# Five small loads change from the SP queue to the ScalarE queue, and every engine's block order is rewritten

**Profile.** One profiled execution on the slowest core, in us unless ns is written; L12 is line 12 of the kernel. 1 busy time (PEld: TensorE's weight loads), 2 busy tenths in 40 slices (PEclk: granted clock), 3 DMA queues, 4 the chain that ended last, 5 costly groups with the idle time before them and its releaser, 6 DMA issues.

```text
span 2789.3 us, 62848 instructions
## 1 busy us (share of the span) xinstructions
PE 2655.1 (95%) x24004; PEld 2261.6 (81%) x24004; DVE 1758.8 (63%) x3463; ACT 1535.0 (55%) x2637; POOL 966.1 (35%) x954
## 2 busy tenths in 40 slices
PE   7999999999479999999999999999999999999997
PEld 6999999999456878888787787888778778878876
DVE  2444444443455877787676787777767667767753
ACT  3444444443235656666665666666656566666662
POOL 3334333432112333433333333343333233333333
PEclk9999999999668999999999999999999999999998
DMA  6243433310534445545545645554555654555431
GB/s 182 89 128 105 139 113 118 98 53 9 154 77 95 114 103 115 122 106 113 130 118 142 131 105 112 118 123 106 129 122 130 140 116 109 111 111 121 104 82 34
DMA packets 326714, 308.69 MB, mean 111 GB/s; under 512 B 130320, under 2 KB 252608, under 8 KB 326416
## 3 DMA queue, kind: packets, MB, share of 16 engines
q1 hardware_dynamic: 316336, 279.10, 42.5%
q10 hardware_dynamic: 10080, 25.57, 3.0%
HBM read 118.89 MB, written 51.93 MB: 61 GB/s over the span
## 4 chain that ended last, share of the span: by engine, by line
PE 48%; SPq 11%; DMA 7%; DVE 4%; issue 3%; ACT 1%; POOL 0%; POOLq 0%; DVEq 0%; ACTq 0%
PE gbank L2630 7%; PE obank L2554 6%; SPq L1609 6%; PE obank L2469 5%; DMA qc_cat<-qc_hl 5%; PE score L2570 4%; PE score L2520 3%; PE obank L2601 3%; PE score L2534 3%; PE gbank L2484 3%; PE gbank L2469 2%; PE gbank L2476 2%; PE score L2584 2%; PE gbank L2460 2%; DVE m_a L2234 2%
## 5 line engine op out<-in xcount | busy, mean ns | idle before, releaser
L1956 ACT ACTIVATE p_f<-score 128x1024 f32<-128x1024 f32 (+1 forms) x576 | 563.0, 1023 | 237.1 <-PE score L2534 203.6
L2234 DVE TENSOR_REDUCE m_a<-score 128x4 f32<-128x1024 f32 x384 | 459.4, 1218 | 102.3 <-PE score L2520 102.2
L1906 POOL TENSOR_TENSOR h_c<-h_f,h_c 128x512 fp32r<-128x512 f32 x192 | 246.9, 1286 | 367.3 <-DVE h_c L2301 364.1
L2630 PE MATMUL gbank<-w_down,h_c 128*128 128x256 f32 x2304 | 328.8, 293 | 1.6 <-POOL h_c L1906 1.6
L2630 PEld LDWEIGHTS gbank<-w_down,h_c 128*128 128x128 f32 x2304 | 293.5, 192 | 11.2 <-POOL h_c L1906 1.8
L1299 PE MATMUL m_ps<-m_comb,m_w 128*128 128x256 f32 x2304 | 297.6, 285 | 1.5 <-PEq L258 1.5
L1299 PEld LDWEIGHTS m_ps<-m_comb,m_w 128*128 128x128 f32 x2304 | 280.7, 188 | 5.6 <-issue 3.6
L1828 POOL TENSOR_TENSOR x_b<-x_b,bias_a 128x512 f32<-128x512 f32 x48 | 62.4, 1301 | 592.1 <-DMA bias_a<-rows_L 592.1
L2245 DVE TENSOR_REDUCE m_b<-score 128x12 f32<-128x924 f32 x144 | 145.8, 1013 | 183.7 <-PE score L2570 183.7
L820 POOL TENSOR_TENSOR m_hhl<-m_hf,m_hhl 128x512 fp32r<-128x512 f32 x96 | 124.5, 1297 | 290.0 <-DVE m_hhl L1085 289.5
L2554 PE MATMUL obank<-p_f,v_s 128*20 128x256 f32 x3072 | 220.3, 422 | 0.0
(11 more groups left out here) (288 smaller groups left out, 5345.8 us busy)
## 6 DMA issues: line engine op xcount, KB each, us to landing
q_cat<-q_hl SPq DMA_DIRECT2D x288, 128.0 KB, 3.4
k_cat<-k_hl SPq DMA_DIRECT2D x288, 128.0 KB, 4.6
qc_cat<-qc_hl SPq DMA_DIRECT2D x288, 128.0 KB, 3.7
split_L<-m_cut SPq DMA_DIRECT2D x36, 512.0 KB, 3.0
x_a<-x_after_L SPq DMA_DIRECT2D x48, 256.0 KB, 2.8
x_b<-x_after_L SPq DMA_DIRECT2D x48, 256.0 KB, 2.7
kc_cat<-cross_keys SPq DMA_DIRECT2D x96, 115.5 KB, 3.2
cross_keys<-m_kvk SPq DMA_DIRECT2D x162, 64.0 KB, 2.2
```

The costliest lines, as they stand in the source:

```text
L1906: e.tensor_tensor(h_c[:, 1, 2 * i:2 * i + 2, :], h_f[:, i % 2, :, :], h_c[:, 0, 2 * i:2 * i + 2, :].bitcast(F32), ALU.subtract).then_inc(S ...
L1956: e.activation(slot(phase, i)[0:n, :], score[i % 2].ap[0:n, :, :].rearrange("p h n -> p (h n)"), ACT.Exp, scale=SCALE).then_inc(ex.sem, 1)
L2234: e.tensor_reduce(m_a[:, :, i::NPAIR].rearrange("p t h -> p h t"), score[i % 2].ap[:, :, :].rearrange("p h (t k) -> p h t k", t=TT), AX.X, ...
L2630: mm = e.matmul(B_DOWN.ap[:, tt, :], h_c[:, xp, 2 * i + c, tt * P:(tt + 1) * P], W["down"][:, i, wp, c, :], start=(i + wp + xp + c == 0), ...
```

**Timings so far.**

| what | before |
|---|---|
| time, median of 3 runs (lowest to highest) | 2815.85 us (2812.02 to 2822.34) |
| the profiled execution: its time, its span | 2791.37 us, 2789.3 us |
| PE (TensorE matmul) busy | 2655.1 us, 95% |
| PEld (weight load) busy | 2261.6 us, 81% |
| DVE (VectorE) busy | 1758.8 us, 63% |
| ACT (ScalarE) busy | 1535.0 us, 55% |
| POOL (GpSimd) busy | 966.1 us, 35% |
| mean granted TensorE clock | 0.964 |
| chain that ended last | PE 48%, SP's queue 11%, DMA 7%, DVE 4% |

**Reference program.**

```python
mod = silu(t_emb) @ adaln_w + adaln_b
sh_sa, sc_sa, g_sa, sh_ff, sc_ff, g_ff = split(mod[:, None, :], 6, axis=-1)
xm = _ln(x) * (1.0 + sc_sa) + sh_sa
q, k, v = split_heads(xm @ qkv_w + qkv_b)              # 16 heads of 16
x = x + g_sa * (_attend(q, k, v) @ sa_proj_w + sa_proj_b)
q = _heads(_ln(x) @ q_w + q_b)
k, v = split_heads(context @ kv_w + kv_b)              # 77 tokens
x = x + _attend(q, k, v) @ ca_proj_w + ca_proj_b
xm = _ln(x) * (1.0 + sc_ff) + sh_ff
x = x + g_ff * (gelu(xm @ fc1_w + fc1_b) @ fc2_w + fc2_b)
```

**Modification.** Five loads (`load_self_gate`, `load_cross_keys`, `load_cross_values`, `load_mlp_bias`, `load_mlp_gate`, with the helper `row_load`) are issued in ScalarE's queue instead of SP's. Their bodies and waits stay as they are; six transfers a unit change queue. The lists of blocks of all five queues are reordered, and the PSUM table is drawn anew. No arithmetic is changed. The core of the diff:

```diff
-        B_T, B_QXT, B_XT, B_KQ, B_MT, B_QK, B_RB, B_QQ, B_OC, B_DOWN, B_KMT, B_V, B_CXT, B_RA = (
-            g0, o1, g1, g0, o0, o0, o1, o1, o1, g0, o0, g1, g1, g0)
-        B_UP, B_KP = (o1, g0, o0, g1), (score[0], score[1], score[0])
+        B_RA, B_V, B_T, B_XT, B_QQ, B_MT, B_KQ, B_RB, B_QK, B_OC, B_DOWN, B_CXT, B_KMT, B_QXT = (
+            g1, o0, o0, g0, o0, g1, g1, o1, o0, g1, g0, o1, g1, o1)
+        B_UP, B_KP = (g1, g0, o1, g0), (score[0], score[1], score[0])
...
 # SP, a list that repeats
             for n in range(0, 59):
-                self_max_rows_out(n - 8, 1)
                 query_rows_high(n - 7)
                 cross_query_rows_low(n - 9)
                 cross_query_rows_high(n - 9)
                 query_rows_low(n - 7)
...
-                load_cross_values(n - 7)
-                load_cross_keys(n - 8)
-                load_mlp_gate(n - 10)
                 cross_sums_out(n - 9)
-                load_x(n - 5)
                 cross_pack(n - 9)
-                load_self_gate(n - 7)
                 cross_recips_out(n - 9)
-                load_mlp_bias(n - 10)
                 self_max_rows_out(n - 7, 0)
+                self_max_rows_out(n - 7, 1)
...
 # ScalarE, the new list from the cross heads to the first self weights
+                load_mlp_bias(n - 10)
+                load_mlp_gate(n - 11)
+                cross_weights(n - 9, 0)
...
+                load_self_gate(n - 7)
+                load_cross_keys(n - 7)
+                load_cross_values(n - 8)
+                mlp_act(n - 10, 0)
+                mlp_act(n - 10, 1)
+                next_up(n - 10, 1)
+                self_max_high(n - 7)
+                gelu_table(n - 11)
+                cross_x_out(n - 8)
+                queries_high(n - 6)
+                next_queries(n - 6)
+                mlp_act(n - 10, 2)
+                cross_queries_high(n - 8)
...
+                exp_table(n - 2)
...
 # VectorE: self_max 6 and 7 stand ahead of the cross norm and of the MLP's first high part
-                cross_stats(n - 6)
-                mlp_h_high(n - 8, 0)
-                self_max(n - 5, 6)
+                self_max(n - 5, 7)
                 cross_normed(n - 6)
                 cross_recips(n - 7)
-                self_max(n - 5, 7)
+                self_max_low(n - 5)
+                mlp_h_high(n - 8, 0)
                 cross_x_low(n - 6)
...
+                cross_stats(n - 5)
+                self_max(n - 4, 6)
...
 # TensorE
                 up(n - 6, 2)
+                self_max_rows(n - 3)
                 cross_turned(n - 4)
                 queries(n - 2)
-                self_max_rows(n - 3)
                 cross_queries(n - 4)
                 up(n - 6, 3)
                 cross_recips_spread(n - 5)
-                keys(n - 2)
                 self_scores(n - 3, 0)
                 self_scores(n - 3, 1)
+                keys(n - 2)
                 cross_projected(n - 5)
-                down(n - 6, 0)
                 self_scores(n - 3, 2)
                 self_scores(n - 3, 3)
-                self_values(n - 3, 0)
+                down(n - 6, 0)
+                down(n - 6, 1)
                 self_scores(n - 3, 4)
-                down(n - 6, 1)
                 down(n - 6, 2)
                 self_scores(n - 3, 5)
                 cross_plain(n - 4, 0)
-                mlp_turned(n - 5)
+                self_values(n - 3, 0)
                 cross_plain(n - 4, 1)
```

More of the change, by code:

```diff
@@ L1711, in load_residual @@
                 row_load(a, bias_a, 1, S["A_bias"])
[L1713 to L1740, removed]
             def cross_query_rows_high(a):
@@ L1751, in cross_query_rows_low @@
                     low_rows(a, qc_cat, NT, qc_hl, S["K_ql"], (0, 1, 0), S["K_qcat"])
[L1753 to L1765, removed]
             def store(d):
@@ L1802, in _ @@
                 query_rows_low(n - 7)
+                key_rows_high(n - 7)
                 key_rows_low(n - 7)
-                key_rows_high(n - 7)
                 self_sums_out(n - 8)
+                load_residual(n - 8)
                 cross_max_rows_out(n - 9, 0)
                 cross_max_rows_out(n - 9, 1)
-                load_residual(n - 8)
                 self_recips_out(n - 8)
                 self_pack(n - 8)
+                load_x(n - 5)
                 store(n - 11)
-                load_cross_values(n - 7)
-                load_cross_keys(n - 8)
-                load_mlp_gate(n - 10)
                 cross_sums_out(n - 9)
-                load_x(n - 5)
                 cross_pack(n - 9)
-                load_self_gate(n - 7)
                 cross_recips_out(n - 9)
-                load_mlp_bias(n - 10)
                 self_max_rows_out(n - 7, 0)
+                self_max_rows_out(n - 7, 1)
             e.wait_ge(*S["C_store"].at(NU - 1))
@@ L1913, in mlp_sum @@
                     e.tensor_tensor(y_c[:, :, :], y_c[:, :, :], res_c[:, :, :], ALU.add).then_inc(S["C_yo"].sem, 1)
[L1915 to L1927, removed]
+            for n in range(0, 58):
+                cross_rstd(n - 8)
+                mlp_h_low(n - 10, 0)
+                mlp_h_low(n - 10, 1)
+                self_rstd(n - 5)
+                mlp_h_low(n - 10, 2)
+                mlp_residual(n - 10)
+                cross_residual(n - 8)
+                mlp_h_low(n - 10, 3)
+                mlp_rstd(n - 9)
+                self_out_gated(n - 7)
+                self_residual(n - 7)
+                mlp_sum(n - 10)
         @block.scalar
@@ L2057, in load_own, with row_load, load_self_gate, load_cross_keys @@
                 e.dma_start(dst, src).then_inc(signal.sem, 16)
+            def row_load(u, dst, i, signal):
+                e.dma_start(dst[:, :], rows[layer(u)][u % NB, i * D:(i + 1) * D].unsqueeze(0).to_broadcast([P, D])
+                            ).then_inc(signal.sem, 16)
+            def load_self_gate(a):
+                if not live(a):
+                    return
+                if a:
+                    e.wait_ge(*S["T_og"].at(a - 1))
+                row_load(a, gate_a, 0, S["A_gate"])
+            def load_cross_keys(a):
+                if not live(a):
+                    return
+                if a >= 2:
+                    e.wait_ge(*S["B_stp"].at(a - 2))
+                elif a == 0:
+                    e.wait_ge(s_ones, 2)
+                at = a % NB * NC_TOK
+                for hf in range(2):
+                    e.dma_start(kc_cat[a % 2][64 * hf:64 * hf + QROWS, :, 0:NC_TOK].bitcast(F32),
+                                kc_rows[layer(a) - 1, hf, :, :, :, at:at + NC_TOK].rearrange("d i m n -> (d i) m n")
+                                ).then_inc(S[f"K_kcat{a % 2}"].sem, 16)
+            def load_cross_values(a):
+                if not live(a):
+                    return
+                if a >= 2:
+                    e.wait_ge(*S["B_pv"].at(a - 2))
+                at = a % NB * NC_TOK
+                e.dma_start(vc_s[a % 2][:, :, :].rearrange("k h c -> k (h c)"),
+                            vc_rows[layer(a) - 1, at:at + NC_TOK, :]).then_inc(S[f"K_vs{a % 2}"].sem, 16)
+            def load_mlp_bias(c):
+                if not live(c):
+                    return
+                if c:
+                    e.wait_ge(*S["C_res"].at(c - 1))
+                row_load(c, bias_c, 3, S["C_bias"])
+            def load_mlp_gate(d):
+                if not live(d):
+                    return
+                if d:
+                    e.wait_ge(*S["C_y"].at(d - 1))
+                row_load(d, gate_c, 2, S["C_gate"])
             def last_of_layer(u):
@@ L2128, in _ @@
             for n in range(0, 59):
[L2129 to L2146, removed]
                 self_heads(n - 8, 0)
@@ L2149, in _ @@
                 cross_max_high(n - 9)
+                mlp_modulated(n - 10)
+                self_modulated(n - 6)
+                next_rest(n - 4)
+                next_values(n - 7)
                 next_down(n - 11, 0)
-                self_modulated(n - 6)
+                load_mlp_bias(n - 10)
+                load_mlp_gate(n - 11)
                 cross_weights(n - 9, 0)
-                next_down(n - 11, 1)
                 cross_weights(n - 9, 1)
                 cross_weights(n - 9, 2)
-                next_values(n - 7)
+                next_down(n - 11, 1)
@@ L2157, in _ @@
                 cross_weights(n - 9, 3)
+                cross_heads(n - 9, 0)
+                cross_heads(n - 9, 1)
+                next_up(n - 10, 0)
                 next_down(n - 11, 2)
-                cross_heads(n - 9, 0)
-                next_rest(n - 9)
-                cross_heads(n - 9, 1)
                 next_down(n - 11, 3)
+                load_self_gate(n - 7)
+                load_cross_keys(n - 7)
+                load_cross_values(n - 8)
+                mlp_act(n - 10, 0)
@@ L2163, in _ @@
+                mlp_act(n - 10, 1)
+                next_up(n - 10, 1)
+                self_max_high(n - 7)
                 gelu_table(n - 11)
```

(77 more changed lines are left out.)

**Predicted.** TensorE was taken to bound the kernel, with most idle time in the qc_cat wait. Gains of 0.6 and 0.6 us less 1.0 us gave 0.2 us a unit, about 10 us over 48 units: 2805 us, range 2768 to 2858.

**After the run.** The edit saved 0.52% of the run time.

The changed kernel takes 2791.96 us (median of 20 runs, 2781.7 to 2821.44); the kernel before took 2811.48 us in as many runs (2787.88 to 2825.99). The ratio is 0.9948, with a 95% interval of 0.9923 to 0.9972: 0.5% faster. The two profiled executions show little of it, 2788.61 us against 2791.37 us, because the profiled run of before is one of the quickest of its kernel. So what follows rests on waits and clocks, and on runs of parts of the change.

What follows compares the result with a forecast made beforehand.

Steps and rivals of the forecast that it cites:

- The bound: TensorE, busy 392.69 of 400 us, bounds the 48 units; orders can return only its idle 7.3 us, about 36 us in all.
- Earlier start of the copies: On SP's queue, q copies wait for the queries alone, not the 1.20 us of max rows: 0.6 us gained a unit.
- An emptier queue: The MLP's bias row leaves SP's queue, removing 0.59 us of issue and a competing transfer: 0.6 us gained a unit.
- The block of self values behind the wait: On TensorE, the first self values block moves behind the qc_cat wait, so 1.0 us less work covers the transfer.
- the sum of the unit: Per unit, 1.2 us gained at the qc_cat wait against 1.0 us lost cover: net 0.2 us, about 10 us over 48.
- The way to end slower: Queries' high parts set the copies' start, so they land no earlier: 48 us lost, about 2864 us; slower by over 0.5%: 0.31.
- Six more issues on ScalarE: The six issues on ScalarE, busy 251 of 400 us, should be hidden.

**Why the prediction was right in its number and wrong in its cause.**

**The main cause.** The 0.5% comes from the five loads leaving SP's queue. With the loads alone moved, none of them late, the kernel took 2780.2 us against 2804.2 us, a ratio of 0.9912 (0.9885 to 0.9939). The new orders add nothing to that: the whole change stands at 0.9948, so on top of the loads they come to about 0.9948 / 0.9912 = 1.0036, with an interval of about 0.0036 either way (the loads stood at somewhat different places in the two kernels); without the loads' move they make the kernel 2.0% slower (2866.5 us). The loads gain time because SP issues its transfers in order, some 0.6 us each, and fell behind in some units: in the kernel before 14 of 44 units (all but the first four) started the copies of the queries over 3.7 us after the queries' first matmul, where the median is 3.63; with the loads moved 3 did, in the changed kernel 1. Eight of the 14 are among the first eight units of a layer. Between 1000 and 2600 us TensorE waited 10.0 us for the cross queries' copies in such late units, with the loads moved 1.2 us.

**The bound: right in part.** The prediction said that TensorE sets the time, that its idle share is the most an order can return (7.3 us in 400, 36 us in all), and that the wait for the cross queries' rows is most of it. That wait is 19.8 of 35.4 us of idle time between 1000 and 2600 us. But idle time is not the limit. Leaving out two of the six copies took the wait to 4.5 us, and the kernel gained 66 us; in the profiled executions TensorE's busy time for the same 24004 matmuls fell from 2655.1 to 2620.1 us, as the granted clock fell to half 4 times in place of 7 between 900 and 2680 us.

**Earlier start of the copies, estimated at 0.6 us: measured 1.0 us.** The first copy starts 2.63 us after the queries' first matmul in place of 3.63.

**An emptier queue, estimated at 0.6 us: not found in ordinary units.** From SP's last issue to the landing of the last copy the median is 3.66 us before, 3.62 us after, and 3.61 us with the loads alone moved. Even in the unit from which the prediction read its numbers the bias row delayed nothing: it was issued at 1414.14 for 0.59 us, and the rows of maxima not before 1415.15, so SP's queue stood idle 0.42 us between them. The loads' worth is issue time in the units in which SP has no such slack, not transfers that compete. The Trainium skill, "DMA: Bandwidth & Descriptors", section "Issuing engines are not separate DMA queues", says that transfers run on the same 16 DMA engines whoever starts them, and that a second issuing engine saves only the time it takes to start them. The trace agrees: the landing time is unchanged, and what moved is when SP gets to its next issue. The page calls that time usually small relative to the transfer itself; here taking six issues a unit off SP was worth 0.9% of the kernel's time.

**The block of self values behind the wait, priced as 1.0 us less cover: right for the copies, incomplete as a price.** Earlier start and lost cover cancel within an ordinary unit. But putting the block back ahead made the changed kernel about 1% slower (2824.7 us), since it covers VectorE's maxima between two score blocks; without it TensorE waits 0.55 us there.

**The step that failed** is the sum of the unit: 1.2 us gained less 1.0 us lost, 0.2 us in each of 48 units, 10 us. It took one unit for all. The wait of 1.37 us was read in the second unit of a new layer; between 1000 and 2600 us 21 of some 40 units waited for these copies at all. Of the sum's three terms one is not there in ordinary units and the other two cancel, so that 10 us were forecast and 19.5 us measured is luck. What the loads return lies in the late units, which the sum didn't know, and in the clock, for which it had no term.

**The clock.** In the traces TensorE's granted clock between 900 and 2680 us falls to half 7 times in the kernel before, 8 times in the changed one, 5 times with the loads alone moved. Every fall but one of these 20 comes within 4 us of the end of a wait of TensorE, of 0.2 to 2.6 us, and lasts some 3 to 14 us. Not every wait has a fall behind it: of the 39 waits of 0.9 us or more in these traces 18 have. Over the same 43 units the kernel with the loads alone moved takes 24.1 us less than the kernel before; 10.8 us of that are idle time of TensorE, and 13.3 us are busy time, with 44 us at half clock in place of 65, which by the two levels accounts for at most 10 of the 13.3. For the changed kernel one pair of traces shows no such difference (65 us at half clock in both), and only the means of many runs do. From the mean clock of a run, with two levels, the time at half clock is 2 x (1 - clock) x time: 250 us in the kernel before (mean of 28 runs), 229 us in the changed one (20 runs), in the traces most of it ahead of and behind these units. Across runs each microsecond of it goes with 0.36 us of time in the kernel before and 0.43 us in the changed one, so an estimate from these figures is that about 8 of the 19.5 us go with the clock. That is a correlation; it doesn't show what set the clock. The Trainium skill, "TensorE: Matmul & The Clock Gate", Part 1, describes a gate with a full and a half level that depends on how busy TensorE has been; the granted clock of 1.00 and 0.51 around a wait of 2.05 us agrees.

**The way to end slower** was put as copies that start no earlier, with 48 us lost. Nearly that happened when the loads were left in SP's queue: the copies started at 3.67 us and the kernel took 2866.5 us against 2810.3 us. So the new orders depend on the loads' move.

**Six more issues on ScalarE, said to be hidden:** so with the loads alone moved, where TensorE waited 0.4 us for ScalarE between 1000 and 2600 us. In the changed kernel it waited 8.2 us, where the kernel before shows none and the new orders without the loads 1.7 us. And with the orders of before and the gate row at its new place the kernel took 3019.6 us, since the row then came too late for the product that needs it.

**What stays open:** which of the new orders costs the 0.4 to 0.9% was not isolated, and the lower of these figures is at the edge of the noise. Over the same 43 units TensorE is idle 36.0 us in the changed kernel and 25.9 us with the loads alone moved. Between 1000 and 2600 us the candidates are its waits for ScalarE (8.2 us against 0.4), the maxima rows (5.2 against 3.3) and the self recips (3.3 against 1.2), and the clock falls behind the longest. Why the copies land late in some units that start them in time is open too.

**What to carry to other kernels.**

When one queue issues nearly all small transfers in order, look at it where it is late (here often after a change of layer), not in the ordinary unit: a queue with slack in most units can be late in others, and a load that nobody waits for delays the one that somebody does. Move a load together with a look at when its user needs it in that order; the same move gave 0.9% with the gate row an iteration earlier and cost 7.6% with it 0.1 us ahead of its user. Test the parts of a joint change apart and with the binding wait removed, since a reorder that looks harmless under a binding wait can be a loss that the other part pays for.

**What the runs showed that was not expected.**

A TensorE wait of 0.55 us for VectorE was followed by a fall of the granted clock in seven of its 37 occurrences between 1000 and 2600 us, in the changed kernel with the self values put ahead, while waits of 0.56 and 0.57 us for the copies went by without one in the kernel before. The spread between runs goes with the mean granted clock, with a correlation of about -0.8 in 28 runs of the kernel before (2793 to 2825 us) and in 20 of the changed one: a single profiled execution can't show half a per cent here. In the six runs with the loads alone moved, which lie within 14 us, there is no such correlation.
